# A graph network on one core: the first layer's pre-activation stays in PSUM

## The diff under test

The addition writes its sum back into the first half of `ps_ag` instead of into a tile in SBUF. The exponential and the clipping read the sum there. The tile `pre`, which also held the product, is replaced by `prod`, which holds only the product, and the wait on an earlier reduction moves from the addition to the product.

```diff
-        pre = s.sb("pre", [P, 2, G, d])
+        prod = s.sb("prod", [P, 2, G, d])
...
-                    a.activation(feat[:, t, :, :], pre[:, t, :, :], ACT.Exp, bias=c.minus_1[:, 0:1]).then_inc(ex_ready, 1)
+                    a.activation(feat[:, t, :, :], ps_ag[t][:, :, 0:d], ACT.Exp, bias=c.minus_1[:, 0:1]).then_inc(ex_ready, 1)
...
                     dve.wait_ge(ag_ready, at.g(ahead + 1))
-
-                    wait(dve, dot_ready, at.g(ahead + 1 - 2))
-                    v.tensor_tensor(pre[:, t, :, :], ps_ag[t][:, :, 0:d], bt[:, q, :, :], ALU.add).then_inc(pre_ready, 1)
+                    v.tensor_tensor(ps_ag[t][:, :, 0:d], ps_ag[t][:, :, 0:d], bt[:, q, :, :], ALU.add).then_inc(pre_ready, 1)
...
-                    v.scalar_tensor_tensor(feat[:, t, :, :], feat[:, t, :, :], 1.0, pre[:, t, :, :], ALU.min,
+                    v.scalar_tensor_tensor(feat[:, t, :, :], feat[:, t, :, :], 1.0, ps_ag[t][:, :, 0:d], ALU.min,
                                            ALU.max).then_inc(feat_ready, 1)
...
                     dve.wait_ge(feat_ready, at.g(ahead + 1))
-                    v.scalar_tensor_tensor(pre[:, t, :, :], feat[:, t, :, :], 1.0, ps_ag[t][:, :, d:2 * d],
+
+                    wait(dve, dot_ready, at.g(ahead + 1 - 2))
+                    v.scalar_tensor_tensor(prod[:, t, :, :], feat[:, t, :, :], 1.0, ps_ag[t][:, :, d:2 * d],
                                            ALU.subtract, ALU.mult).then_inc(prod_ready, 1)
...
-                    v.tensor_reduce(dot[:, t, :], pre[:, t, :, :], AX.X, ALU.add).then_inc(dot_ready, 1)
+                    v.tensor_reduce(dot[:, t, :], prod[:, t, :, :], AX.X, ALU.add).then_inc(dot_ready, 1)
```

## What the kernel has to compute

```python
fcat = concatenate([ni, nj, ni - nj, edge_attr[:, :65]], axis=1)   # ni = x[src], nj = x[tgt]
f = elu(fcat @ Wf + bf) * mask
q = ni @ Wq
k = f @ Wk
a = tanh(q * k * scale @ Wa)
numerator = exp(a)
denominator = exp(segment_sum(a, src))[src]
z = (numerator / denominator) * f
aggr = segment_sum(z, src)
```

## Where the time went without the edit

| quantity | value |
|---|---|
| time, median of 3 | 8734.85 us (8732.45 to 8739.01) |
| the profiled execution's own time, and its span | 8748.28 us, 8746.4 us |
| mean granted TensorE clock | 0.850 |
| busy, share of the span | PE 57%, VectorE 60%, ScalarE 44%, GpSimd 72% |
| the changed stage: first and last addition (L1101) start | 2379.2 us and 4592.9 us |

### Profiler output for the unedited kernel

The page is one execution under the profiler, slowest core; times in us unless marked ns, Lnnn a source line. Parts: engine busy times, 40 slices in busy tenths (PEclk is TensorE's granted clock), DMA queues, the critical chain, the costliest instruction groups (busy, mean ns, idle before and its releaser), DMA issues. The chain is left out here.

```text
span 8746.4 us, 194271 instructions
## 1 busy us (share of the span) xinstructions
PE 4978.1 (57%) x44832; PEld 4141.3 (47%) x44833; DVE 5251.2 (60%) x18608; ACT 3827.2 (44%) x11245; POOL 6308.4 (72%) x6844
## 2 busy tenths in 40 slices
PE   0222222222388888888874544444444478878887
PEld 0111111111277777777763444444444366657776
DVE  6666666666677777777766222222222377778888
ACT  3000000000277777777772222222222255558887
POOL 0777777777377777777762777777777766659998
PEclk9999999999999999999996555555555598889999
DMA  4222222222143333333350222222222233328887
GB/s 154 56 56 56 56 56 56 56 56 56 57 157 79 79 78 79 78 79 78 79 70 25 80 79 79 79 79 79 79 79 79 80 71 71 72 65 209 207 207 196
DMA packets 904035, 762.88 MB, mean 87 GB/s; under 512 B 352948, under 2 KB 810867, under 8 KB 903988
## 3 DMA queue, kind: packets, MB, share of 16 engines
q1 hardware_dynamic: 692698, 392.17, 18.0%
q0 software_dynamic: 188224, 341.43, 13.5%
q10 hardware_dynamic: 23066, 28.74, 0.9%
HBM read 479.93 MB, written 281.95 MB: 87 GB/s over the span
## 5 line engine op out<-in xcount | busy, mean ns | idle before, releaser
L1022 POOL DMA_INDIRECT layer_bt<-table_b,layer_row x1708 | 1682.0, 985 | 650.7 <-issue 508.0
L1357 POOL DMA_INDIRECT rows_by_target<-send_msg,send_want x1708 | 1644.5, 963 | 668.9 <-issue 519.8
L592 POOL DMA_INDIRECT rows_by_source<-sort_edge,sort_row_i x1612 | 1567.1, 972 | 682.9 <-issue 481.2
L1421 PE MATMUL send_ps_x<-lut_x,send_hot_t 128*128 x5124 | 896.7, 365 | 1069.7 <-ACT send_msg L1382 1059.2
L1421 PEld LDWEIGHTS send_ps_x<-lut_x,send_hot_t 128*128 128x128 bf16 x5124 | 685.8, 139 | 1235.0 <-issue 1181.5
L1401 DVE COPY send_msg<-send_ps_x 128x384 f32<-128x384 f32 x427 | 238.1, 558 | 1586.8 <-DMA rows_by_target<-send_msg,send_want 1586.8
L1203 PE MATMUL layer_ps_ag<-lut,layer_hot_t 128*128 x5124 | 873.8, 277 | 374.5 <-DVE layer_pre L1113 369.9
L553 PE MATMUL sort_pre<-sort_hot,earlier_b 128*128 128x392 bf16 x403 | 204.1, 506 | 1539.4 <-DVE sort_hot L491 1539.4
L573 ACT ACTIVATE sort_edge<-sort_lo 128x12 f32 (+1 forms) x403 | 87.5, 217 | 1922.3 <-DMA sort_edge<-edge_attr 1876.8
L1786 POOL TENSOR_SCALAR target_hot<-iota,target_dest,target_weight 128x128 f32<-128x128 f32 x902 | 784.6, 876 | 103.6 <-DVE target_weight L1874 96.4
L553 PEld LDWEIGHTS sort_pre<-sort_hot,earlier_b 128*128 128x128 bf16 x403 | 42.1, 104 | 1624.4 <-DVE sort_hot L491 831.5
(11 more groups left out here) (237 smaller groups left out, 13397.5 us busy)
## 6 DMA issues: line engine op xcount, KB each, us to landing
target_msg<-rows_by_target SPq DMA_DIRECT2D x451, 256.0 KB, 3.8
weights_row<-rows_by_target SPq DMA_DIRECT2D x451, 136.0 KB, 2.6
layer_row<-rows_by_source SPq DMA_DIRECT2D x427, 140.0 KB
target_line<-sources_by_target SPq DMA_DIRECT2D x451, 128.0 KB, 3.4
sort_edge<-edge_attr SPq DMA_DIRECT2D x402, 140.0 KB, 2.4
layer_bt<-table_b,layer_row POOLq DMA_INDIRECT x1708
rows_by_target<-send_msg,send_want POOLq DMA_INDIRECT x1708, 2.4
rows_by_source<-sort_edge,sort_row_i POOLq DMA_INDIRECT x1612, 2.4
```

Of the source, the lines that this page charges most:

```text
L592: nc.gpsimd.indirect_dma_start(c.rows_s[:, :], bass.IndirectOffsetOnAxis(row_i[:, q, 0, j:j + 1], 0), edge[:, q, j, :], None).then_inc(edg ...
L1022: nc.gpsimd.indirect_dma_start(bt[:, q, j, :], None, c.tab_b[0:pl.n, :], bass.IndirectOffsetOnAxis(row_i[:, q, j, DST:DST + 1], 0)).then_i ...
L1357: nc.gpsimd.indirect_dma_start(c.rows_d[:, :], bass.IndirectOffsetOnAxis(want[:, q, j:j + 1], 0), msg[:, q, j, :], None).then_inc(sent[q], 16)
L1421: last = t_.matmul(ps_x[t][:, j, 0:W], hot_t[:, t, j * P:(j + 1) * P], c.lut_x[:, bass.ds(blocks[j // UNIT[0]] * (3 * W) + k * W, W)], sta ...
```

## Timing with the edit

Faster: a run takes 0.72% less time than it did.

The kernel after takes 8672.33 us (8671.34 to 8675.3) against 8735.82 us before (the median of four executions now): 63.5 us less, ratio 0.9928 with a 95% interval of 0.9911 to 0.9945. The profiled execution has a span of 8670.7 us at a mean granted clock of 0.848.

The account below looks back on a forecast made before the run. GpSimd's gathers were taken to bound the loop. Their stretch, 57.4 us over 1472 gathers, made about 67 us for 1708; less a quarter for the one-hot rows, 50 us go, from 8735 to 8685 us, range 8662 to 8727.

Parts of the forecast that it names:

- one term of its sum: In the changed loop: the one-hot rows' part of the gathers' stretch, put at a quarter of about 67 us.
- What bounds the loop: GpSimd's gathers set the changed loop's pace; time saved on VectorE, ScalarE or TensorE is hidden.
- Which gathers are long: Gathers starting during the clipping take 1.27 us, beside the one-hot rows 1.00, during the addition 0.94.
- The size: Of about 67 us of gather stretch in the loop, 50 us go, from 8735 to 8685 us.
- the whole excess: Stretch of all 1708 gathers of the loop over 0.947 us each: about 67 us, the most that can be gained.
- The quarter: Share of the loop's gather stretch that the one-hot rows were said to keep after the change.
- That the one-hot rows make most of the long gathers: Rival in the loop: one-hot rows, just before the clipping, make most stretch; some 15 us go, 8720 us; within 0.2% 0.17.
- that the gathers would drift into them: Same rival's other form: gathers drift into the one-hot rows instead; some 15 us go, 8720 us; within 0.2% 0.17.
- That PSUM would stretch VectorE's turn by more than its idle time: Rival in the loop: PSUM adds say 1.3 us, so 427 groups each lose 0.1 us, 8778 us; slower 0.05.

## Review

### Why the prediction was right, and one term of its sum mis-sized

**The cause.** Before, VectorE's clipping (the smaller of the exponential and 1, then the larger of that and the pre-activation) read both tensors from SBUF. A gather of GpSimd that started while the clipping ran was held until the clipping ended, 0.28 us in the mean. GpSimd sets the loop's pace with 1708 gathers one after another, so each hold went to the end. The change lets the clipping read one tensor from PSUM, and the holds are gone: the gathers took 1682.0 us before and 1619.1 after, 62.9 us less, where the kernel gained 63.5; all but 3.4 of the 62.9 us are long gathers that became ordinary ones. With the clipping alone put back to two SBUF inputs the kernel took 8732 us, and its gathers 1677.1; with the clipping alone moved to PSUM, and the addition and the exponential left in SBUF, it took 8677 us, and its gathers 1616.1. The kernel before took 8743 us beside them. Moving this one operand is enough for the whole gain.

**What bounds the loop: right.** The prediction said that only what shortens a gather counts. A second clipping from PSUM, 0.69 us more for VectorE in each group, left the time at 8676 us. The exponential's 721 to 687 ns and the addition's 692 to 699 ns left no mark: with both as they were before, and only the clipping moved, the kernel took 8677 us.

**Which gathers are long: right, though one of the rows behind it shows little.** The prediction compared single meetings in the timeline: 0.94 us beside the addition, 1.27 beside the clipping, 1.00 beside the one-hot rows. The first of these could not show it: that addition had begun only 0.01 us before the gather, and a clipping that begins so late can leave a gather alone with two SBUF inputs too (the last section has the count). The long count bears the prediction out. With an addition that began over 0.045 us before the gather and ran on, 159 gathers lost 0.2 us in all. Over 1800 us of the kernel before, every one of the 156 gathers that took over 0.1 us too long had the clipping running 0.17 us after its start, and of the 295 gathers of the kernel after that met the clipping in the same way none took that long.

**The size: the direction and most of it right, one term mis-sized.** The prediction took 67 us as the whole excess, the gathers' busy time less the count times the median, and left a quarter of it, about 17 us, to the one-hot rows; that made 50 us of gain and 8685 us, where 8672 were measured. The quarter was set from one meeting without a count, and this is the term that was wrong. Counted from 2600 to 4400 us, gathers beside the one-hot rows carried 5.4 of 57.2 us, some 9%; and what is left after the change is 1619.1 less 1708 x 0.945, 5 us. With a tenth in place of the quarter the sum gives 60 us and 8675 us, which is nearer to the measured time than two timings of the kernel before are to each other (8735.82 and 8743.32).

**The rivals.** That the one-hot rows make most of the long gathers, or that the gathers would drift into them, did not happen: as many start beside them as before, and lose 0.02 us in the mean (5.4 us in 276 of 1395 gathers before, 5.2 us in 295 of 1438 after). That PSUM would stretch VectorE's turn by more than its idle time of about 1 us was far off: the addition became 7 ns longer and the clipping 5 ns shorter.

**A size that failed later.** Doing the clipping twice, each time with two SBUF inputs, was expected to cost 67 us or far more. It cost 11.7 us in the kernel's time and 20.7 us in its gathers. Half as many again gathers were held (272 instead of 180 over 1800 us), each for about as long (0.26 instead of 0.28 us). Two such instructions in a row hardly ever hold more than one gather, since the next gather starts when both are over, and half of the single ones held a gather already. So the price can't be had from the number of instructions alone.

### What to carry to other kernels

Where GpSimd sets the pace with indirect DMAs, look at the spread of one gather's time and not only at its mean: a median of 947 ns beside a longest of 1477 ns means that something holds single ones, and the timeline tells which instruction of another engine runs at their start. Take one of that instruction's two SBUF inputs from PSUM if it is there anyway (here the second; the first was not tried); VectorE itself gains nothing by it (684 to 679 ns), and still this kernel gained 0.7%. Count the meetings over a long stretch before sizing them: one meeting gave a quarter to a cause that had less than a tenth.

### What the runs showed of the hardware that was not expected

What decides whether a clipping with two SBUF inputs holds a gather is which of the two starts first. If the clipping has begun over 0.045 us before the gather and still runs 0.13 us after the gather's start, the gather ends 0.82 us after the clipping's end. This gives the time of each of the 210 gathers so met in the loop of the kernel before to within 0.01 us: one that started 0.24 us behind the clipping took 1.27 us, and with the clipping alone put back to SBUF, one that started 0.06 us behind took 1.45 us.

A clipping that begins with the gather or after it holds nothing; within the 0.045 us before the gather's start both happen. In the kernel with two such clippings, 92 of them began at a gather's start or up to 0.11 us after it and ran on, and no such gather was over 3 ns longer than the median. One of these, from that kernel's timeline:

```profile
3505.51 0.94 POOL L1022 DMA_INDIRECT layer_bt<-table_b,layer_row  x1 [0.30 <-issue]
...
3505.61 0.69 DVE L1110 SCALAR_TENSOR_TENSOR layer_feat<-layer_feat,layer_pre 128x512 f32<-128x512 f32 x1
```

The clipping that begins in the first moment of a gather is itself delayed a little. In the kernel before the longest took 764 ns, against 684 in the mean, and it is one of these:

```profile
3669.46 0.76 DVE L1107 SCALAR_TENSOR_TENSOR layer_feat<-layer_feat,layer_pre 128x512 f32<-128x512 f32 x1 [0.15 <-issue]
...
3669.50 0.95 POOL L1022 DMA_INDIRECT layer_bt<-table_b,layer_row  x1 [0.30 <-issue]
```

A clipping that began 0.24 us after the gather's start took its ordinary 0.68 us, and the gather its 0.95.

The Trainium skill, SBUF — State Buffer, section "SBUF: two separate sides", says that a VectorE instruction with two SBUF inputs and a GpSimd instruction that reads SBUF exclude each other, and that whichever starts first has the shared ports for its whole length. The traces agree that they exclude each other (the excess of 50.7 us by two SBUF inputs became none with one) and that a clipping that starts first keeps the gather out until its end. For a gather that starts first the rule does not hold: a clipping lost at most 0.08 us to it, and not the gather's 0.95 us.
